# L3's context projection moved from the gated layer's combine stage into L0's, ahead of the norm's turns on two engines

## The chip, the cores and the metric

The kernel runs on one core of one Trainium2 chip. A core has four engines that compute: TensorE (PE in the profile: matrix products and turns, which are products with an identity matrix), VectorE (DVE), ScalarE (ACT) and GpSimd (POOL). A fifth, SyncE (SP), issues DMAs. GpSimd issues the indirect DMAs, which gather rows by a list of indices. The engines run their own instruction lists and meet at semaphores. The metric is the device time of one execution in microseconds (us); lower is better.

## The reference

A batch of 16 sequences of 256 positions with 256 features (`x`, 4096 tokens) passes four layers, each with an attention-like part and a feed-forward part. Each part reads a layernorm of `x` and adds its result to `x`. A context `ctx_2048` of 16 x 256 x 512 is read by several of them.

```python
x = x + _L0_xattn_ref(ctx_2048, _layernorm(x, axis=-1), L0_xattn_b, itok_Bx1_68_817)
x = x + _L0_ffn_ref(_layernorm(x, axis=-1), L0_ffn_router_w, ...)          # 8 experts, top 2, capacity 512
x = x + _L1_xattn_ref(_layernorm(x, axis=-1), ctx_2048, mask_BxS2_if0, ...) # rmsnorm, linear, pooled rows of ctx
x = x + _L1_ffn_ref(_layernorm(x, axis=-1), L1_ffn_gate_w, ...)            # 8 gated experts, top 2, and a shared one
x = x + _L2_xattn_ref(ctx_2048, _layernorm(x, axis=-1), mask_BxS2_ik0, L2_xattn_b)
x = x + _L2_ffn_ref(...)
x = x + _L3_xattn_ref(ctx_2048, _layernorm(x, axis=-1), mask_BxS2_fk1, mask_BxS2_fk1, L3_xattn_W_src, L3_xattn_b_src, ...)
x = x + _L3_ffn_ref(...)
```

The part that is moved is the first line of L3's attention. It depends on the context and on weights alone, not on `x`:

```python
src_trans = jnp.einsum('bsf,of->bso', src, W_src) + b_src    # src is ctx_2048, W_src is 512 x 512
src_trans = src_trans * src_mask[:, :, None]
```

## The kernel before

The kernel is a list of stages with a barrier between them: the next stage begins when every engine has left the one before. A stage's names begin with its short name: `l0e` is L0's experts, `l1n` the combine stage behind them ("L0's combine stage"), `l1i` the linear part of L1's attention, `l1e` L1's gated experts, `l2n` the combine stage behind those ("the gated layer's combine stage", "the gated stage"), `l2a` L2's attention. `all_x` holds x on the chip as 32 tiles of 128 tokens.

A combine stage (`combine_stage`) does two things. It gathers the experts' results: for each of the 32 tiles two rows of 1 KB for each token (64 gathers, L2339, from `results` into a ring of eight buffers `yb`), which VectorE scales and adds to `all_x` (L2366). GpSimd issues a gather only when the add eight places before is done. And it computes the layernorm of the new x (`Norm`), in four quarters of eight tiles: when the adds of a quarter are done, VectorE takes its statistics (L134, L137, L146), GpSimd the reciprocal root (L216), and a quarter or two later VectorE applies the norm (L178).

In L0's combine stage the norm is a double one (a layernorm and then an rmsnorm: a second root for each quarter, three more small VectorE instructions L154 to L156), and it is turned: TensorE transposes the normed tiles, two tiles at a time (L246), ScalarE copies them out as f16 (the high part, L253), and VectorE makes the f16 low part (L189). The last part of VectorE's list is, in this order: low parts of the first quarter, apply of the third, low parts of the second, apply of the fourth, low parts of the third and fourth. The stage also loads `deps`, the 4 MB of pooled rows that the next stage adds (`fetch`, L2328), and the sync engine waits there for it to land. In the gated layer's combine stage the norm is a single one and isn't turned, and nothing is fetched.

`Project` computes L3's projection of the context, 32 tiles of 128 rows, and stores it in DRAM as `proj_kv`, which L3's attention reads much later. Weights come in by one DMA (`c_wf`, L2211), ScalarE casts them to a high part (L2267), VectorE makes the low part (L2295) and that of the bias (L2298, L2300), and only then are the products released. For a tile TensorE turns four blocks of the context (L2241), ScalarE copies the high part out (L2276), VectorE makes the low part (L2305), TensorE does 13 products of 128x512 (L2250, L2253), ScalarE scales the result into `c_kv` (L2283), and the sync engine stores it (L2227). VectorE's share is written into the list of adds by hand: the weights' low part stands before the fifth add (n == 4), and a tile's low part before every second add from the sixth on, with two of each quarter at the start of the next and the last two behind the last quarter.

The order of the sync engine's list in a combine stage is `norm.on_sync`, the fetch and its wait, then `project.on_sync`.

Of the kernel before, what the change touches and what calls it, by code (L numbers as in the profile page):

```python
# [52 lines left out]
def renew_semaphores(nc):  # L53

    nc.clear_and_free_semaphores(SPENT)
    SPENT.clear()
    nc.all_engine_barrier()  # L57
# [200 lines left out]
def norm_stage(nc, name, norm):  # L258
    with Stage(nc, name) as st:
        norm.place(st)  # L260
        with nc.Block() as block:

            @block.sync
            def _(sp):
                norm.on_sync(sp)

            @block.vector
            def _(dve):
                norm.on_vector(dve)

            @block.gpsimd
            def _(pool):
                norm.on_pool(pool)

            @block.tensor
            def _(pe):
                norm.on_tensor(pe)

            @block.scalar
            def _(act):  # L280
                norm.on_scalar(act)
# [2027 lines left out]
def combine_stage(nc, g, name, to, rows, norm, project=None, fetch=None):  # L2309

    NB = 8
    with Stage(nc, name) as st:
        yb = [st.sb(f"yb{i}", [P, D]) for i in range(NB)]
        got = [st.sem(f"got{i}") for i in range(NB)]
        added, fetched = st.sem("added"), st.sem("fetched")
        norm.place(st)
        if project is not None:
            project.place(st, g)  # L2320
        with nc.Block() as block:

            @block.sync
            def _(sp):
                norm.on_sync(sp)
                if fetch is not None:
                    src, dst = fetch
                    sp.dma_start(dst[:, :, :], src.rearrange("b (u p) n -> p (b u) n", p=P)).then_inc(fetched, 16)  # L2328
                    sp.wait_ge(fetched, 16)
                if project is not None:  # L2330
                    project.on_sync(sp)

            @block.gpsimd
            def _(pool):
                def gather(pool, q):
                    for n in range(q * 2 * norm.GQ, (q + 1) * 2 * norm.GQ):
                        if n >= NB:
                            pool.wait_ge(added, n - NB + 1)
                        nc.gpsimd.indirect_dma_start(  # L2339
                            yb[n % NB][:, :], None, rows[:, :],  # L2340
                            bass.IndirectOffsetOnAxis(ap=to.read_row[n % 2][:, n // 2:n // 2 + 1], axis=0)
                        ).then_inc(got[n % NB], 16)
                norm.on_pool(pool, gather)

            @block.vector
            def _(dve):
                if project is not None:
                    project.begin_vector(dve)

                def add(dve, q):  # L2350
                    if project is not None and q == 1:
                        project.lo_part(dve, 6)
                        project.lo_part(dve, 7)
                    elif project is not None and q > 1:
                        project.lo_part(dve, 8 * q - 2)
                        project.lo_part(dve, 8 * q - 1)
                    for n in range(q * 2 * norm.GQ, (q + 1) * 2 * norm.GQ):
                        t = n // 2
                        if project is not None and n == 4:
                            project.weights(dve)  # L2360
                        if project is not None and n % 16 >= 5 and n % 2:
                            project.lo_part(dve, 8 * q + (n % 16 - 5) // 2)
                        dve.wait_ge(got[n % NB], (n // NB + 1) * 16)
                        if n % 2:
                            dve.wait_ge(added, n)
                        nc.vector.scalar_tensor_tensor(g.x[:, t, :], yb[n % NB][:, :],  # L2366
                                                       to.weight[n % 2][:, t:t + 1], g.x[:, t, :],
                                                       ALU.mult, ALU.add).then_inc(added, 1)
                    dve.wait_ge(added, (q + 1) * 2 * norm.GQ)

                def after(dve):
                    if project is not None:
                        project.lo_part(dve, 30)
                        project.lo_part(dve, 31)
                norm.on_vector(dve, add, after)

            @block.tensor
            def _(pe):
                norm.on_tensor(pe)
                if project is not None:  # L2380
                    project.on_tensor(pe)

            @block.scalar
            def _(act):
                norm.on_scalar(act)
                if project is not None:
                    project.on_scalar(act)


class Pack:  # L2390
# [228 lines left out]
def build(nc, io, out):  # L2619
    g = Shared()  # L2620
    with Stage(nc, "all") as st:
        g.x = st.sb("x", [P, NT, D])
        g.ident = st.sb("ident", [P, P])
        g.mhalf = st.sb("mhalf", [P, NT])
        g.mask = st.sb("mask", [P, NT])
        g.bias = [(st.sb(f"bias_hi{i}", [P, NT], F16), st.sb(f"bias_lo{i}", [P, NT], F16)) for i in range(3)]
        g.live = st.sb("live", [P, 3, B])

        g.rows0 = nc.dram_tensor("rows0", (2 * E0 * CAP, 2 * D), F16).ap()
        g.rows1 = nc.dram_tensor("rows1", (BLOCKS * BT, 2 * D), F16).ap()  # L2630
        g.packed = nc.dram_tensor("packed", (E1 * P, 2 * sum(-(-a // P) * b for a, b in GATED_MATS)), F16).ap()
        g.to = [Dispatch(st, "first"), Dispatch(st, "second", blocks=True)]
        g.nc = nc
        proj_kv = nc.dram_tensor("proj_kv", (B, S, 2 * D), F32).ap()
        load_stage(nc, g, io)

        renew_semaphores(nc)
        with Stage(nc, "l0x") as own:
            xn = own.sb("xn", [P, NT, D])
            norm_stage(nc, "l0n", Norm(nc, g, g.x, xn, scale=0.25, live=0))  # L2640
            attention_stage(nc, g, "l0a", 16, io["ctx_2048"], xn, None, keys=0, clears=(g.rows0, g.rows1))
        renew_semaphores(nc)
        pooled = nc.dram_tensor("pooled", (B, S, D), F32).ap()
        results = capacity_layer(nc, g, io, pooled)
        renew_semaphores(nc)
        with Stage(nc, "l1x") as own:
            deps = own.sb("deps", [P, NT, D])
            hi, lo = own.sb("hi", [P, KD, NT * P], F16), own.sb("lo", [P, KD, NT * P], F16)
            with Stage(nc, "l1y") as tmp:
                xn = tmp.sb("xn", [P, NT, D])  # L2650
                combine_stage(nc, g, "l1n", g.to[0], results,
                              Norm(nc, g, g.x, xn, kind="ln_rms", turned=(hi, lo)), fetch=(pooled, deps))

            def post(dve, t, ps, then, k):

                then(nc.vector.scalar_tensor_tensor(at_tile(g.x, t), ps[0], 1.0 / WS, at_tile(g.x, t),
                                                    ALU.mult, ALU.add))
                return nc.vector.tensor_tensor(at_tile(g.x, t), at_tile(g.x, t), at_tile(deps, t), ALU.add)
            linear_stage(nc, g, "l1i", [(hi, lo, io["L1_xattn_W_in"], io["L1_xattn_g_res"])], [(0, D)], post, 1)
        renew_semaphores(nc)  # L2660
        results = gated_layer(nc, g, io)
        renew_semaphores(nc)
        with Stage(nc, "l2x") as own:
            xn = own.sb("xn", [P, NT, D])
            combine_stage(nc, g, "l2n", g.to[1], results, Norm(nc, g, g.x, xn, scale=32 ** -0.5, live=1),
                          Project(io["ctx_2048"], io["L3_xattn_W_src"], io["L3_xattn_b_src"], proj_kv, g.mask))
            attention_stage(nc, g, "l2a", 8, io["ctx_2048"], xn, None, keys=1)
        renew_semaphores(nc)
        self_layer(nc, g, io)
        renew_semaphores(nc)  # L2670
        projected_layer(nc, g, io, proj_kv)
        renew_semaphores(nc)
        with Stage(nc, "l3f") as own:
            xn = own.sb("xn", [P, NT, D])
            norm_stage(nc, "l3g", Norm(nc, g, g.x, xn))
            fp8_stage(nc, g, io, xn, out)
# [36 lines left out]
```

## Time and profile before

| what | value |
|---|---|
| median of the runs shown (3) | 3435.61 us (3434.85 to 3435.68) |
| the profiled execution's own time | 3430.26 us |
| span of the profiled execution, first to last instruction | 3428.5 us |
| TensorE busy | 2567.7 us (75% of the span) |
| VectorE busy | 2356.4 us (69%) |
| ScalarE busy | 1167.4 us (34%) |
| GpSimd busy | 920.8 us (27%) |
| mean granted clock of TensorE | 0.884 of full |

Times inside the profile count from the span's start. The profiled execution's own time is the span and what lies around it. A share over the whole span is a mean over stages with different limits; what a stage costs is seen in the rows of that stage. The granted clock is given as a share of 2.4 GHz, so 0.50 is 1.2 GHz.

### The profile page before, as it was taken

The numbers are of one execution on the slowest core, as the hardware profiler recorded it, in microseconds if no ns is written. First come the engines' busy times: TensorE is split into PE (matmuls) and PEld (weight loads), VectorE is DVE, ScalarE is ACT, GpSimd is POOL, SyncE is SP. The second block draws the span as 40 slices with busy tenths as digits, with TensorE's granted clock in tenths as the row PEclk, the third lists the DMA queues.
The fourth block names the chain that finished last, engine by engine and source line by source line (L and its number), as shares of the span: only waits on it lengthen the run. The fifth ranks groups of instructions, "written<-read, shape, count | busy, mean of one in ns | idle before, by whom it ended". The sixth has DMA issues, their size and how long they took to land. (4 is left out here: it accounts for less than half of the span.)

```text
span 3428.5 us, 59216 instructions
## 1 busy us (share of the span) xinstructions
PE 2567.7 (75%) x21316; PEld 1670.9 (49%) x21316; DVE 2356.4 (69%) x6032; ACT 1167.4 (34%) x2018; POOL 920.8 (27%) x1305
## 2 busy tenths in 40 slices
PE   2997245899914397997899473996699999769952
PEld 1443234566612266885466341443465555546641
DVE  6998533666547764665677768997666555767768
ACT  0885233433201213112356212772222222226601
POOL 3441422010062260114564203871000000034102
PEclk9998578999957599998999685998799999889975
DMA  3330356222140026665511012100100000011001
GB/s 108 120 118 29 107 191 239 95 75 75 55 136 22 21 91 240 226 226 190 196 51 33 10 49 86 40 28 5 59 9 12 1 1 1 1 48 45 14 12 49
DMA packets 158124, 266.74 MB, mean 78 GB/s; under 512 B 22603, under 2 KB 106105, under 8 KB 151844
## 3 DMA queue, kind: packets, MB, share of 16 engines
q1 hardware_dynamic: 131172, 186.97, 16.3%
q0 software_dynamic: 17904, 76.23, 6.6%
q8 instruction: 163, 2.67, 0.3%
q10 hardware_dynamic: 8784, 0.04, 0.2%
q14 instruction: 101, 0.83, 0.1%
HBM read 175.25 MB, written 88.34 MB: 77 GB/s over the span
## 5 line engine op out<-in xcount | busy, mean ns | idle before, releaser
L1340 ACT ACTIVATE l2e_hf<-l2e_H 128x512 f32<-128x512 f32 x208 | 124.2, 597 | 376.7 <-PE l2e_H L1296 376.7
L1376 DVE CAST l2e_hh<-l2e_hf 128x512 f16<-128x512 f32 x208 | 88.8, 427 | 127.7 <-ACT l2e_hf L1340 112.8
L645 DVE TENSOR_REDUCE l0a_mx<-l0a_S 128x2 f32<-128x512 f32 x256 | 164.4, 682 | 12.2 <-PE l0a_S L487 11.6
L1296 PE MATMUL l2e_H<-l2o_hi,l2e_w 128*128 128x512 f16 x576 | 152.6, 383 | 14.8 <-DVE l2e_w L1352 14.8
L594 ACT ACTIVATE l0a_pf<-l0a_ST 128x512 f32<-128x512 f32 x256 | 145.9, 598 | 41.0 <-PE l0a_ST L501 35.3
L216 POOL TENSOR_TENSOR l3in_n_rstd<-l3in_n_sq,all_mhalf 128x8 f32<-128x8 f32 x4 | 7.1, 1768 | 557.1 <-DVE l3in_n_sq L146 557.1
L1296 PE MATMUL l2e_H<-l2e_hh,l2e_w 128*128 128x512 f16 x640 | 155.1, 379 | 0.0
L641 DVE CUSTOM_DVE_ANT_0 l2s_masked<-l2s_S,l2s_mq 128x128 f32<-128x128 f32 (+1 forms) x512 | 150.7, 349 | 6.3 <-PE l2s_S L487 5.7
L1296 PE MATMUL l1e_H<-l1b_hi,l1e_w 128*128 128x256 f16 (+1 forms) x936 | 145.3, 275 | 7.8 <-DMA l1e_w<-packed,all_second_weight_row 7.8
L1378 DVE TENSOR_TENSOR l2e_hl<-l2e_hf,l2e_hh 128x512 f16<-128x512 f32 x208 | 144.0, 692 | 7.2
L1340 ACT ACTIVATE l0e_hf<-l0e_H 128x512 f32<-128x512 f32 x128 | 76.4, 597 | 207.2 <-PE l0e_H L1296 207.2
L1296 PE MATMUL l0e_H<-l0p_hi,l0e_w 128*128 128x512 f16 x512 | 134.6, 384 | 10.5 <-DVE l0e_w L1352 10.5
L594 ACT ACTIVATE l2s_pf<-l2s_ST 128x384 f32<-128x384 f32 x256 | 118.7, 491 | 48.1 <-PE l2s_ST L501 45.0
L1311 PE MATMUL l0e_Y<-l0e_w,l0e_hh 128*128 128x256 f16 x1024 | 123.6, 273 | 0.0
L450 POOL TENSOR_SCALAR_AFFINE_SELECT l2s_pf<-l2s_pf 128x256 f32<-128x256 f32 x256 | 101.5, 407 | 42.6 <-ACT l2s_pf L594 40.4
L2339 POOL DMA_INDIRECT l1n_yb<-results,all_first_read x64 | 61.7, 964 | 190.4 <-POOLq L57 171.4
L1340 ACT ACTIVATE l1e_hf<-l1e_H 128x256 f32<-128x256 f32 (+1 forms) x117 | 44.7, 382 | 199.5 <-PE l1e_H L1296 199.5
L1311 PE MATMUL l2e_Y<-l2e_w,l2e_hh 128*128 128x192 f16 x1024 | 108.1, 246 | 0.0
L1311 PEld LDWEIGHTS l0e_Y<-l0e_w,l0e_hh 128*128 128x128 f16 x1024 | 100.2, 98 | 13.3
L1296 PEld LDWEIGHTS l1e_H<-l1b_hi,l1e_w 128*128 128x128 f16 (+1 forms) x936 | 97.1, 107 | 16.1 <-DMA l1e_w<-packed,all_second_weight_row 8.0
L487 PE MATMUL l0a_S<-l0a_kT,l0a_qT 64*128 64x256 f16 x512 | 94.5, 285 | 12.2 <-DVE l0a_mx L645 11.5
L1296 PEld LDWEIGHTS l2e_H<-l2e_hh,l2e_w 128*128 128x128 f16 x640 | 62.6, 98 | 75.5
(696 smaller groups left out, 7469.0 us busy)
## 6 DMA issues: line engine op xcount, KB each, us to landing
l0e_wf<-in_L_ffn_w SPq DMA_DIRECT2D x16, 1024.0 KB, 8.0
rows<-l0a_zeros SPq DMA_DIRECT2D x16, 640.0 KB, 6.0
l1u_rb<-rows SPq DMA_DIRECT2D x20, 512.0 KB, 5.4
results<-l1e_y SPq DMA_DIRECT2D x39, 256.0 KB, 3.6
packed<-l0d_wp SPq DMA_DIRECT2D x8, 1088.0 KB
l0a_kv<-in_ctx SPq DMA_DIRECT2D x16, 512.0 KB, 4.2
rows<-l0a_zeros SPq DMA_DIRECT2D x16, 512.0 KB, 5.0
l0d_p_cx<-in_ctx SPq DMA_DIRECT2D x16, 512.0 KB, 4.1
```

The source lines that it names most:

```text
L216: self.nc.gpsimd.tensor_tensor(out=(self.rstd, self.rstd2)[which][:, g], in0=(self.sq, self.sq2)[which][:, g], in1=self.g.mhalf[:, 0:self.GQ],
L450: nc.gpsimd.affine_select(out=t, in_=t, compare_op=ALU.is_ge, fill=0.0, base=0, pattern=[[0, TB], [1, P]], channel_multiplier=-1).then_inc ...
L487: m = pe.matmul(S_ps[n % 2][:, s_at[u]:s_at[u] + key_to[u]], qT[h % RING][r0:r0 + rows, j, u * P:u * P + P], kT[h % RING][r0:r0 + rows, j, ...
L594: nc.scalar.activation(pf[n % NPF][:, 0:used], ST_ps[n % 2][:, 0:used], ACT.Exp).then_inc(probs, 1)
L641: m = nc.vector.tensor_tensor_reduce(masked[n % 2][u][:, 0:key_to[u]], ps[:, s_at[u]:s_at[u] + key_to[u]], mq[:, S - key_to[u]:S], 1.0, -3 ...
L645: m = nc.vector.tensor_reduce(mx[h % 2][:, :, i], ps[:, :].rearrange("p (u k) -> p u k", u=TB), AX.X, ALU.max)
L1296: mm = pe.matmul(bank[0:fn, :], W[par][0:kn, at + k * wd + f0:at + k * wd + f0 + fn], X, start=(done == 0), stop=(done == k_all - 1))
L1311: mm = pe.matmul(Y[u][:, 0:wd], X[0:kn, k, u * P:u * P + P], W[par][0:kn, at + k * wd:at + (k + 1) * wd], start=(done == 0), stop=(done == ...
L1340: nc.scalar.activation(hf[q % 4][0:fn, :], pair_of(q, lay)[0][0:fn, :], lay.func, scale=1.0 / WS).then_inc(acted, 1)
L1376: nc.vector.tensor_copy(high, v).then_inc(hi_done, 1)
L1378: nc.vector.tensor_tensor(low, v, high, ALU.subtract).then_inc(split, 1)
L2339: nc.gpsimd.indirect_dma_start(yb[n % NB][:, :], None, rows[:, :], bass.IndirectOffsetOnAxis(ap=to.read_row[n % 2][:, n // 2:n // 2 + 1], ...
```

## The change

Two edits. `Project` is handed to L0's combine stage (`l1n`) and no longer to the gated layer's (`l2n`). And in every combine stage the projection's list on TensorE and on ScalarE now stands ahead of the norm's; before, it stood behind. In `l2n` the norm's lists on these two engines are empty, so there the second edit moves nothing.

```diff
             @block.tensor
             def _(pe):
-                norm.on_tensor(pe)
                 if project is not None:
                     project.on_tensor(pe)
+                norm.on_tensor(pe)
 
             @block.scalar
             def _(act):
-                norm.on_scalar(act)
                 if project is not None:
                     project.on_scalar(act)
+                norm.on_scalar(act)
...
                 combine_stage(nc, g, "l1n", g.to[0], results,
-                              Norm(nc, g, g.x, xn, kind="ln_rms", turned=(hi, lo)), fetch=(pooled, deps))
+                              Norm(nc, g, g.x, xn, kind="ln_rms", turned=(hi, lo)),
+                              Project(io["ctx_2048"], io["L3_xattn_W_src"], io["L3_xattn_b_src"], proj_kv, g.mask),
+                              fetch=(pooled, deps))
...
-            combine_stage(nc, g, "l2n", g.to[1], results, Norm(nc, g, g.x, xn, scale=32 ** -0.5, live=1),
-                          Project(io["ctx_2048"], io["L3_xattn_W_src"], io["L3_xattn_b_src"], proj_kv, g.mask))
+            combine_stage(nc, g, "l2n", g.to[1], results, Norm(nc, g, g.x, xn, scale=32 ** -0.5, live=1))
```

The sync engine's list at the start of L0's combine stage, after the change; `l1x_deps` is the 4 MB load, `l1n_c_wf` the weights, `l1n_c_bf` the bias, `l1n_c_cb` the context:

```order
L2328 DMA l1x_deps<-pooled 128x32x256
L2211 DMA l1n_c_wf<-in_L_xattn_W_src 128x4x512 [waits l0a_kv_in1]
L2214 DMA l1n_c_bf<-in_L_xattn_b_src 1x512 [waits l0a_maxed]
L2214 DMA l1n_c_bf<-in_L_xattn_b_src 1x512
L2222 DMA l1n_c_cb<-in_ctx 128x2x512 x3
```

Before the change the list of this stage held the 4 MB load alone. The names of the semaphores waited for are those of earlier stages that used the same ones; the wait in the second row is the one for the 4 MB load.

VectorE's list at the start of the same stage, as one piece of the difference; `l1n_yb` are the gathered rows, `l1n_c_wl` the weights' low part, `l1n_c_lo` the low part of a tile:

```order
-L2366 SCALAR_TENSOR_TENSOR all_x<-l1n_yb,all_first_weight,all_x 128x256 x16
+L2288 MEMSET l1n_c_bf 128x512
+L2289 MEMSET l1n_c_ones 128x128
+L2290 TENSOR_SCALAR l1n_c_scale<-all_mask 128x32
+L2366 SCALAR_TENSOR_TENSOR all_x<-l1n_yb,all_first_weight,all_x 128x256 x4
+L2295 SCALAR_TENSOR_TENSOR l1n_c_wl<-l1n_c_wf,l1n_c_wh 128x2048
+L2298 COPY l1n_c_brow<-l1n_c_bh 128x512
+L2300 SCALAR_TENSOR_TENSOR l1n_c_brow<-l1n_c_bf,l1n_c_bh 32x512
+L2366 SCALAR_TENSOR_TENSOR all_x<-l1n_yb,all_first_weight,all_x 128x256
+L2305 TENSOR_TENSOR l1n_c_lo<-l1n_c_T,l1n_c_hi 128x512
```

The sixteen adds of the first quarter stood together; now the weights' and the bias's low parts stand behind the fourth of them, and low parts of tiles between the later ones.

TensorE's list at the end of the same stage after the change; `l1n_c_Q` is the product of a tile, `l1n_n_ps` the norm's turns, `l1i_ps` the next stage:

```order
L2250 MATMUL l1n_c_Q<-l1n_c_brow,l1n_c_ones 128x512
L2253 MATMUL l1n_c_Q<-l1n_c_wh,l1n_c_hi 128x512 x4
L2253 MATMUL l1n_c_Q<-l1n_c_wl,l1n_c_hi 128x512 x4
L2253 MATMUL l1n_c_Q<-l1n_c_wh,l1n_c_lo 128x512 x4
L246 MATMUL l1n_n_ps<-all_ident,l1y_xn 128x128 x64
L2321 UNCONDITIONAL_BRANCH
L1471 UNCONDITIONAL_BRANCH
L1484 MATMUL l1i_ps<-l1i_wh,l1x_hi 128x256 x2
```

Before, the 64 turns were all that TensorE did in this stage; now they stand behind the last of the 32 tiles' products. ScalarE's list has the 16 copies of the turns behind its last copy of a projected tile in the same way.

## Rows read from the trace of the kernel before

**Rows 1.** Timeline, sync engine: start us, duration us, engine, line, DMA.

```profile
955.45 0.36 SPq L2328 DMA_DIRECT2D l1x_deps<-pooled  x1
...
1068.00 0.37 SPq L1443 DMA_DIRECT2D l1i_wf<-in_L_xattn_W_in  x1
...
1579.94 0.37 SPq L2211 DMA_DIRECT2D l2n_c_wf<-in_L_xattn_W_src  x1
...
1703.66 0.38 SPq L368 DMA_DIRECT2D l2a_kv<-in_ctx  x1
```

**Rows 2.** Groups of instructions, 955 to 1068: count, busy us, mean ns, idle before.

```profile
L2339 POOL DMA_INDIRECT l1n_yb<-results,all_first_read x64 | 61.7, 964 | 190.4 <-POOLq L57 171.4 <-issue 15.3 <-DVE all_x L2366 3.7
...
L216 POOL TENSOR_TENSOR l1n_n_rstd<-l1n_n_sq,all_mhalf 128x8 f32<-128x8 f32 x8 | 13.3, 1676 | 3.5 <-DVE l1n_n_sq L146 3.1 <-DVE l1n_n_sq L156 0.4
...
L253 ACT ACTIVATE l1x_hi<-l1n_n_ps 128x512 f16<-128x512 f32 x16 | 9.6, 597 | 127.1 <-PE l1n_n_ps L246 127.1
...
L155 DVE TENSOR_TENSOR l1n_n_sq<-l1n_n_sq,l1n_n_mv 128x8 f32<-128x8 f32 x4 | 0.7, 176 | 0.1
```

**Rows 3.** Timeline, VectorE's fifth and last add in L0's combine stage [idle before].

```profile
967.27 0.48 DVE L2366 SCALAR_TENSOR_TENSOR all_x<-l1n_yb,all_first_weight,all_x 128x256 f32<-128x256 f32 x1 [0.26 <-DMA l1n_yb<-results,all_first_read]
...
1044.12 0.48 DVE L2366 SCALAR_TENSOR_TENSOR all_x<-l1n_yb,all_first_weight,all_x 128x256 f32<-128x256 f32 x1 [1.15 <-DMA l1n_yb<-results,all_first_read]
```

**Rows 4.** Waits, 955 to 1068: total us, times, longest us.

```profile
PE l1n_n_ps L246 <- DVE l1y_xn L178: 75.0, 1, 75.0
```

**Rows 5.** Busy us by stretch: PE, PEld, DVE, ACT, POOL, granted clock, DMA share, GB/s.

```profile
955.00:1068.00 113.00, 13.14 (x64) 11.08 (x64) 66.69 (x196) 9.55 (x16) 75.03 (x72) 0.55 0.37 112
...
1594.00:1601.00 7.00, 6.67 (x25) 3.65 (x26) 4.71 (x10) 1.76 (x3) 5.33 (x6) 0.62 0.55 170
1601.00:1650.00 49.00, 49.00 (x260) 26.34 (x258) 29.22 (x79) 17.71 (x31) 32.41 (x32) 1.00 0.74 235
1650.00:1701.00 51.00, 50.44 (x260) 26.16 (x258) 36.31 (x107) 18.25 (x31) 23.12 (x21) 1.00 0.56 188
```

**Rows 6.** Timeline, VectorE's first and last low parts of L0's combine stage.

```profile
1051.79 2.48 DVE L189 TENSOR_TENSOR l1x_lo<-l1n_n_ps,l1x_hi 128x512 f16<-128x512 f32 x4
...
1067.03 0.69 DVE L189 TENSOR_TENSOR l1x_lo<-l1n_n_ps,l1x_hi 128x512 f16<-128x512 f32 x1 [0.16 <-ACT l1x_hi L253]
```

**Rows 7.** Timeline, gated stage: two tiles' turns, and low parts behind a burst.

```profile
1665.48 0.60 PE L2241 MATMUL l2n_c_T<-all_ident,l2n_c_cb 128*128 128x128 f32 x4
...
1667.53 1.28 DVE L2305 TENSOR_TENSOR l2n_c_lo<-l2n_c_T,l2n_c_hi 128x512 f16<-128x512 f32 x2
...
1668.72 0.60 PE L2241 MATMUL l2n_c_T<-all_ident,l2n_c_cb 128*128 128x128 f32 x4
```

**Rows 8.** Timeline, gated stage: weights' cast and low part, last projected tile.

```profile
1585.18 1.91 ACT L2267 ACTIVATE l2n_c_wh<-l2n_c_wf 128x2048 f16<-128x2048 f32 x1 [12.54 <-DMA l2n_c_wf<-in_L_xattn_W_src]
...
1590.73 2.29 DVE L2295 SCALAR_TENSOR_TENSOR l2n_c_wl<-l2n_c_wf,l2n_c_wh 128x2048 f16<-128x2048 f32 x1
...
1700.47 0.69 ACT L2283 ACTIVATE l2n_c_kv<-l2n_c_Q,l2n_c_scale 128x512 f32<-128x512 f32 x1 [2.12 <-PE l2n_c_Q L2253]
```

**Rows 9.** Timeline, VectorE at the end of the gated stage.

```profile
1686.81 0.48 DVE L2366 SCALAR_TENSOR_TENSOR all_x<-l2n_yb,all_second_weight,all_x 128x256 f32<-128x256 f32 x1
...
1693.47 1.28 DVE L2305 TENSOR_TENSOR l2n_c_lo<-l2n_c_T,l2n_c_hi 128x512 f16<-128x512 f32 x2
1694.67 0.16 DVE L167 SCALAR_TENSOR_TENSOR l2n_n_rstd<-l2n_n_rstd,all_live 128x8 f32<-128x8 f32 x1
...
1697.65 2.67 DVE L178 TENSOR_SCALAR l2x_xn<-all_x,l2n_n_mv,l2n_n_rstd 128x256 f32<-128x256 f32 x8
```

**Rows 10.** Waits of the sync engine's queue: total us, times, longest us.

```profile
SPq L2321 <- DMA l1x_deps<-pooled: 18.3, 1, 18.3
```

**Rows 11.** DMA issues: count, KB of each, median us from issue to landing.

```profile
self_kv<-l2j_k SPq DMA_DIRECT2D x1, 4096.0 KB, 13.6
...
l1x_deps<-pooled SPq DMA_DIRECT2D x1, 4096.0 KB, 18.7
```

## The prediction

> **What bounds the kernel now.** The program runs stage after stage with all engines meeting in between, so a move between stages is worth what it does to the length of those two. I read the queue rows of the sync engine first, because its first DMA dates each stage [rows 1]: L0's combine stage lasts from 955.45 to 1068.00, 112.55 us, and the gated layer's combine stage from 1579.94 to 1703.66, 123.72 us.
>
> What sets each length is in two more views. In L0's combine stage GpSimd issues 64 gathers of 0.964 us with 15.3 us of issue between them [rows 2]; VectorE's adds follow the landings, the last one ending at 1044.60 [rows 3]. TensorE meanwhile stands idle 75.0 us before its first turn [rows 4], and its granted clock over the stage is 0.55 of full [rows 5]. After the last add come the norm's last steps; the piece from VectorE's first low part at 1051.79 to its last one's end at 1067.72 takes 15.93 us [rows 6]. So this stage is a gather chain plus a tail, with TensorE and ScalarE nearly free.
>
> In the gated layer's combine stage it is TensorE: busy 49.00 of 49 us and 50.44 of 51 at clock 1.00 [rows 5], a tile of the projection each 3.24 us (from one group of four turns to the next, 1665.48 to 1668.72 [rows 7]). The last copy of a projected tile ends at 1701.16 [rows 8], the next stage begins 2.50 us later, when the last store has landed [rows 1]. The norm's last apply ends at 1700.32 [rows 9], just inside.
>
> **The change, part by part.** *What the gated stage gives back.* Without the projection it is a gather chain like L0's, with a norm that turns nothing. From the stage's first DMA to the end of the last add L0's stage takes 1044.60 - 955.45 = 89.15 us [rows 1, 3]. Its norm takes two roots for each quarter, that of the gated stage one; between the first and the last gather that is one root of 1.68 us less [rows 2], with its issue some 1.6 us: 87.55. Behind the last add VectorE now needs 1700.32 - 1687.29 = 13.03 us, of which the projection's two low parts take 1.20 (1693.47 to 1694.67) [rows 9]; left are 11.83. The hand-over to the next stage is 0.28 us in L0's stage (1067.72 to 1068.00). Sum 99.66 us in place of 123.72: **24.1 us saved**.
>
> *When the projection can begin in L0's stage.* There the sync engine first issues the 4 MB load of the pooled rows and waits for it; the wait is 18.3 us and the load lands after 18.7 us [rows 10, 11]. All the projection's loads now stand behind that wait in program order. The nearest other row, a 4 MB store with no gather beside it, takes 13.6 us [rows 11]. I take 18.7, the same transfer beside the same gathers, and keep 13.6 for the range. The Trainium skill, page "DMA: Bandwidth & Descriptors", section "Anatomy of one DMA — SWDGE (gpsimd) path", gives 2.0 us plus the bytes over 436 GB/s for one DMA on GpSimd's path; by it this load would be an estimated 11.6 us and the change's whole cost some 7 us smaller. Both rows here are longer than that.
>
> Then, as in the gated stage: from the weight load's issue to ScalarE's cast 5.24 us, the cast 1.91 [rows 1, 8], and some 0.3 for the sync engine's and VectorE's wake-ups (estimate). So VectorE begins the weights' low part at 955.45 + 18.7 + 5.24 + 1.91 + 0.3 = 981.6. From that instruction to the end of the last copy the projection takes 1701.16 - 1590.73 = 110.43 us today [rows 8], warm-up of the clock included (0.62 over its first 7 us, then 1.00 [rows 5]), and TensorE starts just as cold in L0's stage. I add 0.5 us: in the gated stage VectorE's longest burst lets the next low part, due for the turn at 1668.72, end at about 1668.2 [rows 7], a margin of half a microsecond. The norm here is a double one with three more small instructions of 0.17 us in each burst [rows 2], which uses up the margin; bounds 0 and 3 us. Projection done: 981.6 + 110.43 + 0.5 = 1092.5.
>
> *What waits meanwhile.* VectorE is ready for its fifth add, which today begins at 967.27 [rows 3], and instead waits until 981.6 for the weights' low part that is queued ahead of it, with 2.29 us for that itself [rows 8]: it stands some 17 us. Behind it wait the other adds, the statistics, and GpSimd, which has eight gather buffers and stops after its twelfth gather. This costs nothing as long as the projection is the longer chain, and it is: in the gated stage the last add ends 1687.29 - 1590.73 = 96.6 us after that low part [rows 8, 9], here at 1078, 14 us before the projection ends. Without that cover the 17 us would come on top. The stores of the projected tiles now land inside the tail.
>
> *What is late next.* The norm's turns stand behind the projection on TensorE, their copies behind it on ScalarE, and on VectorE the first low parts stand ahead of the applies of the last two quarters. So the whole 15.93 us tail [rows 6] comes after the projection, where in the gated stage only a store's landing did. Its first low part needs one copy of 0.60 us [rows 2] after ScalarE's last projected tile: 1092.5 + 0.65 + 15.93 + 0.28 = 1109.4 for the next stage's first DMA, against 1068.00. **41.4 us added.**
>
> *Sum.* 41.4 - 24.1 = +17.3 us. The profiled execution took 3430.26 us and would take 3447.6; it lies 5.35 us under the median of the runs shown, so on that scale 3435.61 + 17.3 = **3452.9 us**. The reorder of the two engines touches no other stage: the gated stage's norm has no turns.
>
> *Bounds.* Load 13.6 in place of 18.7: -5.1. Stalls 0 to 3 us: -0.5 to +2.5. Tail: up to +1, should slow turns space ScalarE's first copies (VectorE's last low part waits 0.16 us for one today [rows 6]). The gated stage's gathers: up to 3 us less saved, should VectorE hold them. Together +11 to +24: 3447 to 3460.
>
> **The rivals.** *The projection hides in TensorE's idle time.* The engine stands 75.0 us idle [rows 4] in the stage that receives about 104 us of work (32 tiles of 3.24). The mechanism that would make the change cost nothing is a projection not held by the 4 MB load: its weights' low part would start 18.7 us earlier, at 962.9, the stage would grow 22.7 us, and the sum would be -1.4: 3434 us, no change. It decides from a start before 964.3, 17.3 us earlier than in my sum. Against it is the wait of 18.3 us that stands ahead of those loads [rows 10]; for it, only that nothing in the stage needs the 4 MB.
>
> *TensorE's clock falls in L0's stage.* If each of the three bursts of VectorE lets TensorE run dry and two tiles follow at clock 0.50, each costs another 3.24 us: 19 us more, 3472. For it: the thin margin at 1668.2, and the longer bursts. Against it: the same loop with the same bursts holds 1.00 over 100 us [rows 5]. It decides if the clock drops at one of these bursts at all. The Trainium skill, page "TensorE: Matmul & The Clock Gate", section "A second HAM failure mode: psum-queue depth-cycling", says that short idles between groups that cycle through PSUM banks make the clock fall and rise again; by that rule this rival would be the likely one. The trace disagrees: the projection cycles two banks, with 1.00 in both rows.
>
> *The move acts on neither length.* That would need a stage whose end the projection doesn't set. The gated stage is excluded, TensorE being busy 50.44 of its last 51 us [rows 5]; in L0's stage the projection ends 14 us behind the last add by the sum above. I give this nothing of its own.
>
> **How the numbers follow.** My forecast, +11 to +24 us, has 0.76; the falling clock, above that, 0.12; hidden work, within 0.2% (6.9 us, about what a measurement of this kernel can tell from no change), 0.07; something that I don't see 0.05, of which 0.03 below -0.2%. The time is that of the likeliest, 3453. The range runs from 3446 to 3463: the forecast's cases, a microsecond below, and the mild end of the falling clock, about 0.8 together. Faster by over 0.2% 0.03, within 0.2% 0.07, slower 0.90.
>
> **What would show it.** After the change the sync engine's rows should have the projection's weight load at about 974.4 and not 956; VectorE's weights' low part near 981.6; TensorE with no idle of note until about 1092 at clock 1.00; the norm's first turn right behind, and the next stage's first DMA near 1109. The gated stage should last about 99.7 us. I am wrong if the weight load starts before 965, if the gather chain ends after the projection, if low parts run before the projection is through, or if the clock reads well under 1.00 in between.

## The result

The changed kernel takes 3449.82 us (median of 7 runs), the kernel before 3435.61 us (median of 7). One run of the 7, of 4708 us, and one of e3's below, of 3700 us, came at a low granted clock (0.573 and 0.775); the ratios leave them out, and without them the medians are 3449.53 and 3444.61 us, with which the text goes on. The ratio is 1.0044, with an interval of 1.0032 to 1.0056: the change makes the kernel slower, by 13.9 us by the medians and 15.1 by the ratio. The forecast was 3453 us, slower.

The sync engine's rows of the kernel after date the two stages, as [rows 1] do for before (start us, duration us, engine, line, DMA):

```profile
962.05 0.36 SPq L2328 DMA_DIRECT2D l1x_deps<-pooled  x1
980.56 0.37 SPq L2211 DMA_DIRECT2D l1n_c_wf<-in_L_xattn_W_src  x1
...
1114.38 0.38 SPq L1443 DMA_DIRECT2D l1i_wf<-in_L_xattn_W_in  x1
...
1723.37 0.89 SPq L368 DMA_DIRECT2D l2a_kv<-in_ctx  x2
```

L0's combine stage now lasts 1114.38 - 962.05 = 152.33 us, 39.8 more than before. The gated stage has no DMA of the sync engine at its start any more; its first gather begins at 1625.28, and in L0's stage the first gather follows the first DMA by 0.70 us:

```profile
962.75 1.02 POOL L2339 DMA_INDIRECT l1n_yb<-results,all_first_read  x1 [171.42 <-POOLq L57]
...
1625.28 0.95 POOL L2339 DMA_INDIRECT l2n_yb<-results,all_second_read  x1 [25.53 <-PEq L2321]
...
1710.78 0.48 DVE L2366 SCALAR_TENSOR_TENSOR all_x<-l2n_yb,all_second_weight,all_x 128x256 f32<-128x256 f32 x1 [0.70 <-DMA l2n_yb<-results,all_second_read]
...
1720.42 2.67 DVE L178 TENSOR_SCALAR l2x_xn<-all_x,l2n_n_mv,l2n_n_rstd 128x256 f32<-128x256 f32 x8
```

Counted from 1624.58 it lasts 98.8 us where it lasted 123.72: 24.9 saved. The two stages together grow by 39.8 - 24.9 = 14.9 us, which is the 13.9 of the medians to within a microsecond. The two profiled executions differ by more, 3452.24 - 3430.26 = 22.0 us. Of the other 7.1 us, 6.6 arose ahead of both stages: L0's stage began at 962.05 here and at 955.45 before, behind the same instructions. A second profile of the kernel before shows below that such a shift comes without the change.

Inside L0's stage, a timeline of ScalarE, VectorE and GpSimd after the change (idle before and what ended it in brackets):

```profile
985.92 1.91 ACT L2267 ACTIVATE l1n_c_wh<-l1n_c_wf 128x2048 f16<-128x2048 f32 x1 [49.00 <-DMA l1n_c_wf<-in_L_xattn_W_src]
987.86 2.29 DVE L2295 SCALAR_TENSOR_TENSOR l1n_c_wl<-l1n_c_wf,l1n_c_wh 128x2048 f16<-128x2048 f32 x1 [14.27 <-ACT l1n_c_wh L2267]
991.10 0.48 DVE L2366 SCALAR_TENSOR_TENSOR all_x<-l1n_yb,all_first_weight,all_x 128x256 f32<-128x256 f32 x1
991.86 0.95 POOL L2339 DMA_INDIRECT l1n_yb<-results,all_first_read  x1 [14.23 <-DVE all_x L2366]
...
1083.70 0.48 DVE L2366 SCALAR_TENSOR_TENSOR all_x<-l1n_yb,all_first_weight,all_x 128x256 f32<-128x256 f32 x1
...
1097.45 0.69 ACT L2283 ACTIVATE l1n_c_kv<-l1n_c_Q,l1n_c_scale 128x512 f32<-128x512 f32 x1 [2.12 <-PE l1n_c_Q L2253]
1098.66 2.48 DVE L189 TENSOR_TENSOR l1x_lo<-l1n_n_ps,l1x_hi 128x512 f16<-128x512 f32 x4 [6.01 <-ACT l1x_hi L253]
...
1109.02 5.07 DVE L189 TENSOR_TENSOR l1x_lo<-l1n_n_ps,l1x_hi 128x512 f16<-128x512 f32 x8
```

The chain of the stage reads straight off it: weights late (VectorE idle 14.27 us for them, GpSimd 14.23 us behind VectorE), the projection until 1098.14, the norm's tail, the next stage. The gather chain is through at 1084.18, before the projection. What the engines do in each part (busy us of PE, PEld, DVE, ACT and POOL, granted clock, DMA share, GB/s; [rows 5] are those of before):

```profile
962.00:988.00 26.00, 0.69 (x3) 0.69 (x4) 2.73 (x8) 2.08 (x2) 11.52 (x12) 0.50 0.93 305
...
996.00:1050.00 54.00, 54.00 (x286) 29.07 (x284) 31.09 (x85) 19.12 (x33) 35.53 (x35) 1.00 0.70 227
1050.00:1098.00 48.00, 47.85 (x249) 25.07 (x248) 30.86 (x95) 16.92 (x29) 26.71 (x23) 1.00 0.58 184
```

TensorE is busy for 0.69 us of the first 26, then for 101.85 of the 102 us from 996 on at clock 1.00 (2.4 GHz), and the stage is over 16 us later.

### The profile page after: what moved, and what is told of

Same layout as the page of the kernel before. It is cut to its first block and busy times, and to the rows that moved or that the text cites. A ratio compares the mean times of both kernels' runs of the same rounds, so it can differ in the third digit from the quotient of the medians.

```text
span 3450.5 us, 59215 instructions
## 1 busy us (share of the span) xinstructions
PE 2571.7 (75%) x21316; PEld 1673.2 (48%) x21316; DVE 2355.2 (68%) x6032; ACT 1167.5 (34%) x2018; POOL 919.4 (27%) x1305
## 5 line engine op out<-in xcount | busy, mean ns | idle before, releaser
L1296 PE MATMUL l2e_H<-l2o_hi,l2e_w 128*128 128x512 f16 x576 | 151.8, 382 | 15.1 <-DVE l2e_w L1352 15.1
L541 PE MATMUL l2a_M<-l2a_ident_h,l2a_qs 128*128 128x128 f16 x256 | 21.5, 232 | 111.6 <-POOL l2a_ks L432 108.8
```

Source lines behind the costliest of these rows:

```text
L541: m = pe.transpose(MH_ps[i][:, c * TB + u, :], s[:, u, j * P:j * P + P], ident_h[:, :])
L1296: mm = pe.matmul(bank[0:fn, :], W[par][0:kn, at + k * wd + f0:at + k * wd + f0 + fn], X, start=(done == 0), stop=(done == k_all - 1))
```

## The experiments

The theory from the trace: in L0's stage the 4 MB load, the whole projection and the norm's tail now follow one another, which adds more than the gated stage gives back. The rivals: only the sync engine's wait matters, not the load; the order of VectorE's list at the end matters for the tail; TensorE's time is the cost and no order helps. In the table the change is set against the kernel before of the section above. Times of the kernel before beside the other runs: 3434.37 us (median of 20) for the first four, 3433.27 (21) for the last three.

| kernel | median us | ratio to before | L0's stage us |
|---|---|---|---|
| the change | 3449.53 | 1.0044 [1.0032, 1.0056] | 152.3 |
| e1, wait moved to the end | 3449.0 | 1.0034 [1.0021, 1.0047] | 151.2 |
| e2, 4 MB load behind the weights | 3434.86 | 0.9999 [0.9990, 1.0008] | 138.7 |
| e3, applies ahead of low parts | 3444.61 | 1.0025 [1.0015, 1.0036] | 146.5 |
| e4, e2's load and a split projection | 3411.5 | 0.9926 [0.9914, 0.9939] | 114.3 |
| e5, e2 and e3 together | 3426.7 | 0.9979 [0.9970, 0.9988] | 131.9 |
| e6, split, but behind the 4 MB load | 3423.58 | 0.9974 [0.9965, 0.9983] | 126.1 |
| e7, the kernel before again | 3440.27 (one run) | | 112.0 |

**e1: the wait alone.** The sync engine waits for the 4 MB at the end of its list; the order of the DMAs stays.

```diff
                     sp.dma_start(dst[:, :, :], ...).then_inc(fetched, 16)
-                    sp.wait_ge(fetched, 16)
                 if project is not None:
                     project.on_sync(sp)
+                if fetch is not None:
+                    sp.wait_ge(fetched, 16)
```

> All of the change, but the sync engine's wait for the 4 MB load of the pooled rows stands at the end of its list instead of ahead of the projection's loads; the order of the DMAs is the same. My theory (the transfer ahead in the same queue holds the weights, not only the waiting instruction): the weights' low part starts 2 to 4 us earlier than the 25.8 us after the stage's first DMA that it has with the change, and the whole is 10 to 13 us slower than before. Rival (the wait alone holds them): it starts 15 to 18 us earlier, and the whole comes out between 4 us faster than before and equal to it.

The timeline of e1, sync engine, ScalarE and VectorE:

```profile
963.63 0.36 SPq L2328 DMA_DIRECT2D l1x_deps<-pooled  x1
964.04 10.26 SPq L2211 DMA_DIRECT2D l1n_c_wf<-in_L_xattn_W_src  x1
...
985.84 1.91 ACT L2267 ACTIVATE l1n_c_wh<-l1n_c_wf 128x2048 f16<-128x2048 f32 x1 [47.34 <-DMA l1n_c_wf<-in_L_xattn_W_src]
...
987.79 2.29 DVE L2295 SCALAR_TENSOR_TENSOR l1n_c_wl<-l1n_c_wf,l1n_c_wh 128x2048 f16<-128x2048 f32 x1 [12.61 <-ACT l1n_c_wh L2267]
...
1114.79 0.38 SPq L1443 DMA_DIRECT2D l1i_wf<-in_L_xattn_W_in  x1
```

Counted from the stage's first DMA, the weights are issued 18.1 us sooner than with the change (after 0.41 us in place of 18.51) and are used only 1.7 us sooner (the cast begins after 22.21 us in place of 23.87): the cast begins 21.8 us after the issue, where it begins 5.36 us after it in the changed kernel and 5.24 in the kernel before [rows 1, 8]. The issue alone held the sync engine for 10.26 us, in place of 0.37. The 4 MB load lands 18.7 us after its issue here, at 982.3, and the weights behind it in the same queue land 3.5 us later, wait or no wait. The Trainium skill, page "DMA: Bandwidth & Descriptors", section "Queues, rings and completion order", says that on each DMA engine the descriptors of a ring are consumed in ring order, though they need not complete in it; this trace agrees, with the weights 0.41 us behind the load at the issue and 3.5 us behind it at the landing. The rival that the wait alone is the cost falls. The low part, at 987.79, came 1.65 us earlier than with the change, where I expected 2 to 4, and the whole is slower than before by 14.6 us by the medians and 11.7 by the ratio, where I expected 10 to 13. Whether the weights would pass the 4 MB load on another engine's queue was not run.

**e2: the 4 MB load behind.** It is now issued after the weights, the bias and the first three loads of the context.

```diff
-    def on_sync(self, sp):
+    def on_sync(self, sp, between=lambda: None):
...
                              ).then_inc(self.ctx_in[b % 3], 16)
+            if t == 5:
+                between()
...
-                    src, dst = fetch
-                    sp.dma_start(dst[:, :, :], ...).then_inc(fetched, 16)
                     sp.wait_ge(fetched, 16)
-                if project is not None:
-                    project.on_sync(sp)
```

(The two lines of the 4 MB load move into a function that is handed over as `between`; the wait stands last.)

> All of the change, but the 4 MB load is issued behind the projection's weights, bias and first three context loads, and waited for at the end. My theory (18.5 us of the added time are the projection's late start): the weights' low part starts about 7.5 us after the stage's first DMA in place of 25.8, L0's combine stage takes 133 to 136 us in place of 152.3, and the whole is 2 to 6 us faster than before. Rival (the load only moves its cost, by starving gathers and context loads in the middle of the stage): TensorE waits for context or VectorE for gathers there, half or less is given back, and the whole is 5 us or more slower than before.

The timeline of e2, sync engine, ScalarE and VectorE:

```profile
960.72 0.37 SPq L2211 DMA_DIRECT2D l1n_c_wf<-in_L_xattn_W_src  x1
...
963.53 0.53 SPq L2331 DMA_DIRECT2D l1x_deps<-pooled  x1
...
966.48 1.91 ACT L2269 ACTIVATE l1n_c_wh<-l1n_c_wf 128x2048 f16<-128x2048 f32 x1 [30.89 <-DMA l1n_c_wf<-in_L_xattn_W_src]
...
971.52 0.49 DVE L2372 SCALAR_TENSOR_TENSOR all_x<-l1n_yb,all_first_weight,all_x 128x256 f32<-128x256 f32 x1 [0.52 <-DMA l1n_yb<-results,all_first_read]
971.94 2.28 DVE L2297 SCALAR_TENSOR_TENSOR l1n_c_wl<-l1n_c_wf,l1n_c_wh 128x2048 f16<-128x2048 f32 x1
...
1099.42 0.38 SPq L1443 DMA_DIRECT2D l1i_wf<-in_L_xattn_W_in  x1
```

The place of the 4 MB load is worth the whole loss: with it out of the way the stage is 13.6 us shorter (138.7, where I expected 133 to 136) and the kernel equals the one before, within 0.1%. I had expected 2 to 6 us faster. Most of the difference is a wait that the load had covered: the cast ends at 968.39, but the low part begins at 971.94, because it stands in VectorE's list behind four adds, and the fourth waits for its gather. So the low part is 11.2 us behind the stage's start, not 7.5. Another microsecond came later: the projection took 110.7 us from the low part to the last copy, not 110.3, and the tail 15.9, not 15.4. The DMA table has the load itself, now beside the weights and the context (count, KB, median us from issue to landing), the first row of the changed kernel, the second of e2:

```profile
l1x_deps<-pooled SPq DMA_DIRECT2D x1, 4096.0 KB, 18.5
```

```profile
l1x_deps<-pooled SPq DMA_DIRECT2D x1, 4096.0 KB, 25.8
```

It takes 7 us longer, and nobody waits for it.

**e3: the applies first.** In the double norm VectorE applies the third and the fourth quarter before any low part, so those applies no longer stand behind low parts that wait for turns behind the projection.

```diff
+        self.early = kind == "ln_rms"
...
         self.second(dve, 3)
-        self.lo_parts(dve, 0)
-        self.apply(dve, 2)
-        self.lo_parts(dve, 1)
-        self.apply(dve, 3)
+        if self.early:
+            self.apply(dve, 2)
+            self.apply(dve, 3)
+            self.lo_parts(dve, 0)
+            self.lo_parts(dve, 1)
+        else:
...
```

(Behind `else` stands the old order, for the other norms.)

> All of the change, but in the double norm VectorE applies the norm of the third and fourth quarter ahead of the first low parts of the turned tiles. My theory (behind the projection VectorE's own list sets the tail): the two applies, 2 times 2.6 us, go into the 6.0 us in which VectorE waits for the projection's end, the tail from its first low part to its last shrinks from 15.4 to about 10.2 us, and the whole is 8 to 10 us slower than before in place of 14. Rival (the turns on TensorE or the copies on ScalarE set the tail): less than 2 us are gained, 12 us or more slower than before.

VectorE's timeline at the end of e3's stage, and the sync engine's rows:

```profile
963.49 0.36 SPq L2335 DMA_DIRECT2D l1x_deps<-pooled  x1
...
1094.11 2.67 DVE L179 TENSOR_SCALAR l1y_xn<-all_x,l1n_n_mv,l1n_n_rstd 128x256 f32<-128x256 f32 x8
1096.89 2.67 DVE L179 TENSOR_SCALAR l1y_xn<-all_x,l1n_n_mv,l1n_n_rstd 128x256 f32<-128x256 f32 x8
1100.01 9.66 DVE L190 TENSOR_TENSOR l1x_lo<-l1n_n_ps,l1x_hi 128x512 f16<-128x512 f32 x16 [0.45 <-ACT l1x_hi L260]
...
1109.96 0.38 SPq L1450 DMA_DIRECT2D l1i_wf<-in_L_xattn_W_in  x1
```

The two applies, 5.3 us, now run before the first copy of a turn is there (VectorE still waits 0.45 us for it), and the 16 low parts stand in one piece of 9.66 us. The tail is 9.7 us, not 15.4, and the stage 5.9 us shorter: the order of VectorE's list was worth over a third of the tail. The whole is slower than before by 8.6 us by the ratio and by 10.2 by the medians, at the upper end of the 8 to 10 that I expected.

**e4: half in each stage.** Sixteen tiles of the projection in L0's stage, sixteen in the gated stage, with e2's order of loads. VectorE makes one tile's low part for each three adds, and the pairs at the quarters' starts and behind the last one are gone. The weights are loaded, cast and split twice.

```diff
-    def __init__(self, ctx, w, bias, out, mask):
+    def __init__(self, ctx, w, bias, out, mask, first=0, count=NT):
...
-                        if project is not None and n % 16 >= 5 and n % 2:
-                            project.lo_part(dve, 8 * q + (n % 16 - 5) // 2)
+                        if project is not None and n >= 5 and (n - 5) % 3 == 0 and (n - 5) // 3 < project.count:
+                            project.lo_part(dve, (n - 5) // 3)
...
+                                      first=0, count=NT // 2),
                               fetch=(pooled, deps))
...
-            combine_stage(nc, g, "l2n", g.to[1], results, Norm(nc, g, g.x, xn, scale=32 ** -0.5, live=1))
+            combine_stage(nc, g, "l2n", g.to[1], results, Norm(nc, g, g.x, xn, scale=32 ** -0.5, live=1),
+                          Project(io["ctx_2048"], io["L3_xattn_W_src"], io["L3_xattn_b_src"], proj_kv, g.mask,
+                                  first=NT // 2, count=NT // 2))
```

> The projection is cut in two: tiles 0 to 15 in L0's combine stage, 16 to 31 in the gated layer's, each with its own load of the weights, one low part for three adds in place of one for two, and the 4 MB load behind the projection's first loads. My theory (a stage lasts as long as the longer of gather chain, about 89 us, and projection, now about 55 us and its start): both projections are covered, L0's stage takes 112 to 116 us as before the change and the gated one 99 to 103 as after it, and the whole is 18 to 25 us faster than before. Rival (TensorE has gaps between tiles now, so its granted clock falls to 0.50 and a tile takes 6.5 us, longer than three gathers): both stages are bound by the projection again, about 115 us and more each, and the whole is at most 8 us faster than before.

The sync engine's rows of e4 and the end of its projection and its adds in L0's stage:

```profile
966.55 0.37 SPq L2212 DMA_DIRECT2D l1n_c_wf<-in_L_xattn_W_src  x1
...
1080.85 0.38 SPq L1443 DMA_DIRECT2D l1i_wf<-in_L_xattn_W_in  x1
...
1592.25 0.37 SPq L2212 DMA_DIRECT2D l2n_c_wf<-in_L_xattn_W_src  x1
...
1692.58 0.90 SPq L368 DMA_DIRECT2D l2a_kv<-in_ctx  x2
...
1047.47 0.69 ACT L2286 ACTIVATE l1n_c_kv<-l1n_c_Q,l1n_c_scale 128x512 f32<-128x512 f32 x1 [7.06 <-PE l1n_c_Q L2256]
...
1057.70 0.48 DVE L2367 SCALAR_TENSOR_TENSOR all_x<-l1n_yb,all_first_weight,all_x 128x256 f32<-128x256 f32 x1 [1.01 <-DMA l1n_yb<-results,all_first_read]
```

```profile
990.00:1050.00 60.00, 51.27 (x251) 26.27 (x249) 42.11 (x125) 18.02 (x31) 47.11 (x47) 0.94 0.69 226
...
1615.00:1671.00 56.00, 47.93 (x234) 24.31 (x232) 39.56 (x115) 16.18 (x27) 43.40 (x45) 0.94 0.65 205
```

(The windows of the two stages while the projection runs; columns as above.) Now the projection ends ten microseconds ahead of the last add in L0's stage, and as much in the gated stage (1670.73 and 1680.47). The stages last 114.3 and 100.3 us; against 112.55 and 123.72 before that is 21.6 less, and the medians give 22.9. Each half hides behind the gathers of its stage.

The rival, a clock that falls to 0.50 at gaps, is right in its mechanism and wrong in its size. The mean of 0.94 hides it; TensorE's timeline at the end of the second quarter of L0's stage and two windows of it show it:

```profile
1018.80 0.63 PE L2244 MATMUL l1n_c_T<-all_ident,l1n_c_cb 128*128 128x128 f32 x4 [3.25 <-DVE l1n_c_lo L2308]
...
1020.50 1.91 PE L2256 MATMUL l1n_c_Q<-l1n_c_wl,l1n_c_hi 128*128 128x512 f16 x4
...
1023.75 0.60 PE L2244 MATMUL l1n_c_T<-all_ident,l1n_c_cb 128*128 128x128 f32 x4
```

```profile
1020.50:1023.20 2.70, 2.70 (x8) 1.05 (x7) 2.39 (x6) 0.14 (x1) 2.05 (x2) 0.50 0.58 191
1024.00:1038.00 14.00, 14.00 (x74) 7.27 (x73) 9.49 (x31) 5.39 (x9) 11.59 (x11) 1.00 0.51 157
```

While VectorE does the norm's statistics TensorE is idle for 3.25 us. It starts again at clock 1.00, is then granted 0.50 (1.2 GHz), and is back at 1.00 some 3 us later. The tile there took 4.95 us (turns at 1018.80 to turns at 1023.75) in place of 3.24. The clock falls so once more in L0's stage and once in the gated one, where TensorE is idle for 5.20 us. Apart from these places and each stage's first tiles the clock is 1.00, and the projection stays the shorter chain.

**e5: e2 and e3 together**, the whole projection still in L0's stage.

> The whole projection stays in L0's combine stage, with both edits: the 4 MB load behind the projection's first loads, and the applies of the third and fourth quarter ahead of the first low parts. My theory: the two gains add, since one lies ahead of the projection and one behind it; L0's stage takes about 133 us (138.7 with the first edit, 5.8 less with the second), and the whole is 3 to 8 us faster than before. Rival (with an earlier start the gathers end later relative to the projection, so the tail waits for the last add or for the roots instead): L0's stage stays above 136 us and the whole within 2 us of before.

```profile
956.61 0.37 SPq L2218 DMA_DIRECT2D l1n_c_wf<-in_L_xattn_W_src  x1
...
1088.47 0.38 SPq L1450 DMA_DIRECT2D l1i_wf<-in_L_xattn_W_in  x1
```

131.9 us from e5's sync engine rows, 20.5 less than with the change. e2 had taken 13.6 and e3 5.9, together 19.5: the two causes are separate and add up. So the move itself need not lose; with both lists put right the kernel is 6.6 us faster than before, as expected. Whether e3's order of VectorE's list would also shorten the kernel before was not run, so how much of the 6.6 us the move earns stays open; with the load alone put right (e2) it earns nothing.

**e6: the split behind the 4 MB load.** e4 with the load first and waited for, as in the change.

> The projection cut in two as in the split kernel, but with the 4 MB load first and waited for ahead of the projection's loads, as the change has it. VectorE's fifth add in L0's stage then waits for weights that come some 14 us later than in the split kernel. My theory (the stall costs nothing only while the projection is the longer chain; here the gather chain is, and GpSimd's pace of 1.26 us for a gather leaves nothing to catch up with): L0's stage takes 125 to 131 us in place of 114.2, and the whole is 5 to 13 us faster than before in place of 23. Rival (the eight landed buffers let the chain catch up): L0's stage takes under 119 us, and the whole is 18 us or more faster than before.

The timeline of e6, sync engine, GpSimd and VectorE:

```profile
956.49 0.36 SPq L2329 DMA_DIRECT2D l1x_deps<-pooled  x1
...
1082.62 0.38 SPq L1443 DMA_DIRECT2D l1i_wf<-in_L_xattn_W_in  x1
...
986.36 0.95 POOL L2340 DMA_INDIRECT l1n_yb<-results,all_first_read  x1 [14.27 <-DVE all_x L2361]
...
1059.45 0.48 DVE L2361 SCALAR_TENSOR_TENSOR all_x<-l1n_yb,all_first_weight,all_x 128x256 f32<-128x256 f32 x1 [0.73 <-DMA l1n_yb<-results,all_first_read]
```

GpSimd stands the same 14.3 us as in the changed kernel, but here the gather chain sets the end, and 126.1 - 114.3 = 11.8 us of them count. The whole is 9.7 us faster than before where e4 is 22.9, as expected. That is the price of the stall that the changed kernel hides, measured with its cover taken away (with the load's place in the queue, which goes with it).

**e7: the kernel before once more**, for a second profile.

> The kernel before, once more, for a second profile of it. In the profile with the change L0's combine stage begins at 962.05 and in the first one of before at 955.45, with the same instructions ahead of it. My theory (executions differ there by some microseconds): this one begins between 957 and 966. Rival (the change makes the stages ahead of it longer): it begins within 1 us of 955.45.

```profile
963.98 0.36 SPq L2328 DMA_DIRECT2D l1x_deps<-pooled  x1
...
1075.96 0.37 SPq L1443 DMA_DIRECT2D l1i_wf<-in_L_xattn_W_in  x1
```

L0's stage lasts 112.0 us (112.55 in the first profile) but begins at 963.98, not at 955.45. So in these executions its length is a fair measure, and its start is not.

## Why the prediction was right, step by step

- **The start of the projection.** Predicted 26.15 us from the stage's first DMA to the weights' low part, measured 987.86 - 962.05 = 25.81. That the 4 MB load holds it is shown by e1 and e2; the change's trace alone would have left the wait and the load apart as two theories.
- **The projection.** 110.43 us from the low part to the last copy, and I added 0.5 for a stall; measured 1098.14 - 987.86 = 110.28. The stall did not appear: the double norm's extra instructions did not dry TensorE up, which was busy 54.00 of 54 and 47.85 of 48 us.
- **What waits meanwhile.** VectorE's fifth add began 29.05 us behind the stage's first DMA, 17.2 later than before; the text had some 17. GpSimd stood 14.23 us, and the last add came 14.0 us ahead of the projection's end (1084.18 and 1098.14); the text had 14. Costed at nothing because the projection is the longer chain: right, and e6 shows what it costs without that cover. There the text had 17 us; e6's stage is 11.8 us longer than e4's and 13.6 longer than that of the kernel before, since the gather chain regains a part (its last add ends 103.4 us behind the first DMA, 14.3 later than before).
- **The tail.** Predicted 0.65 and 15.93, measured 0.52 (1098.14 to 1098.66) and 15.43 (1098.66 to 1114.09). By then ScalarE's copies ran ahead of VectorE, and the last eight low parts followed one another without the waits of [rows 6]; in e2, with the same lists, these waits are back and the tail is 15.93 again. e3 shows that 5.8 us of this tail were VectorE's order and not work that had to come last.
- **The gated stage.** Predicted 99.66 us, measured 98.8: VectorE's work behind the last add took 1723.09 - 1711.26 = 11.83, as worked out; the way to the last add was 0.9 us shorter than taken over from L0's stage.
- **The sum.** +41.4 - 24.1 = +17.3 predicted; +39.8 - 24.9 = +14.9 by the stages, +13.9 by the medians. Each term erred to the slow side by half a microsecond or so: the start (0.3), the stall (0.6 with the projection's own difference), the tail (0.6), the gated stage (0.9). The errors added up, so the fit owes nothing to terms that cancelled. The 0.3 us for wake-ups was an estimate without a row: the low part began 0.03 us behind the cast.
- **The rivals.** The falling clock did not come (1.00 in both windows), because TensorE never ran dry. In e4, where it did, the clock fell at three gaps, as that rival said, but an idle stretch of 3.25 us cost the tile behind it 1.7 us, not two tiles 3.24 each, so the 19 us for three bursts were far too many. The hidden projection has its run in e2: without the 4 MB load ahead of it the kernel is within 0.1% of before, as that rival said. One step of it was wrong all the same: it counted the start 18.7 us earlier, and e2's is 14.6 earlier, since the low part then waits for VectorE's fourth add. Its sum of -1.4 us came out as 138.7 - 112.55 - 24.9 = +1.2 by the stages, still within what it called no change. The order of VectorE's list also rules out the start before 964.3 that the text asked for: in the kernel before the fourth add ends at 967.0.

A norm placed ahead of the projection within this stage was not tried: VectorE's low parts of tiles stand between the adds that the norm needs, so by the lists the two would wait for each other.

## What to carry to other kernels

An idle engine is no reason to move work to it: TensorE had 75 us to spare in L0's stage, but what counted was when the work's first load could come and what stood behind its last instruction. Read a move from both ends, the queue in front of the first DMA and the other lists that end behind the last product, and price the stall of a full gather ring even where it is hidden. Where two stages each have a chain of their own, a divided load may hide in both: here half the projection in each made the fastest kernel of those run, 3411.5 us.

## What the runs showed of the hardware

- A 1 MB load issued 0.4 us behind a 4 MB one in the sync engine's queue was used 21.8 us after its issue (e1), against 5.2 to 5.8 with nothing ahead of it (before, the change, e2). Issuing it held the sync engine for 10.26 us, against 0.37. Taking the wait out of the sync engine's list brought the load only 1.7 us forward.
- The 4 MB load lands after 18.5 us beside the gathers alone and after 25.8 us with the weights and the context ahead of it (e2).
- L0's combine stage began between 955.45 and 966.55 us in the nine profiles, with the same instructions ahead of it. Two profiled executions of one kernel (3430.26 and 3440.27 us) differ by 10 us, most of it (8.5) ahead of this stage. What makes the difference stays open; no run was made for it.
- In the changed kernel TensorE was busy 101.85 of 102 us at clock 1.00. In e4, after 3.25 us idle, it began at 1.00 and was granted 0.50 from 1020.5 to 1023.2, then 1.00 again; a mean of 0.94 over 60 us was all that the wide window showed of it.
